# The rotated half of queries and keys: from a second matrix product to a VectorE lane shuffle

## The diff under test

The rotated weight columns, their matrix `turn`, and the two rotated products of each chunk are gone, in the attention stage as in the head. VectorE now reads a plain product's bank twice: once times the cosine, once by a stream shuffle that swaps the halves of each head's 8 lanes into a new tile `swapped`. The multiplication with the sine (its sign now in the constant) reads that tile, a step later, under a semaphore of its own. The plan keeps the step of the plain query and of the plain key, and all other steps; the bank is free for its next user when the shuffle is done. Functions of a path that is not run were also deleted.

```diff
 QKV_COL = 0
-ROT_COL = QKV_COL + 3 * DIM
-IN_COL = ROT_COL + 2 * DIM
+IN_COL = QKV_COL + 3 * DIM
...
+SWAPPED = [lane - lane % HD + (lane + HALF) % HD for lane in range(BLOCK)]
...
+    sin = sin * np.where(np.arange(P) % HD < HALF, -1.0, 1.0)[:, None]
...
-                act.wait_ge(turned_in, ROT)
-                copy(proj_t[:, :], bank[7][:, 2 * P:3 * P])
-                copy(w_hi[:, ROT_COL:IN_COL], bank[7][:, 0:2 * DIM]).then_inc(high_in, 1)
+                act.wait_ge(turned_in, PROJ)
+                copy(proj_t[:, :], bank[7][:, 0:P]).then_inc(high_in, 1)
...
-                for i in range(2):
-                    nc.tensor.matmul(bank[7][:, i * P:(i + 1) * P], raw_qkv[:, i, :], turn[:, :], start=True, stop=True)
-                last = tr(bank[7][:, 2 * P:3 * P], raw_proj[:, :], ident[:, :])
-                last.then_inc(turned_in, 1)
+                tr(bank[7][:, 0:P], raw_proj[:, :], ident[:, :]).then_inc(turned_in, 1)
...
-                dve.wait_ge(high_in, ROT)
-                v.tensor_tensor(w_lo[:, ROT_COL:IN_COL], bank[7][:, 0:2 * DIM], w_hi[:, ROT_COL:IN_COL], ALU.subtract)
...
             at["product"] = [step + 1 for step in self.qk]
-            at["sums"] = [at["product"][1], at["product"][3]]
+            at["swap"] = [step + 1 for step in at["product"]]
+            at["sums"] = list(at["swap"])
...
-        225, 225, 226, 227, 227, 228, 229, 229, 229, 230, 230), residual=232, norm2=(232, 234, 236), qk=(237, 238, 239,
-        240), value=(241, 241), norms=(243, 244), own=dict(xload=76, moments=106, power=112, take_xt=168,
+        225, 225, 226, 227, 227, 228, 229, 229, 229, 230, 230), residual=232, norm2=(232, 234, 236), qk=(237, 239), value=(241, 241), norms=(243, 244), own=dict(xload=76, moments=106, power=112, take_xt=168,
         take_low=199))),
...
         def qk_bank(job, i):
-            return scores[:, 2] if job.wide and i % 2 else side_bank(job)
+            return scores[:, 2] if job.wide and i == 0 else side_bank(job)
...
-                elif i >= 2 or job.twin and i >= 1:
-                    pe.wait_ge(turn_ready, 4 * job.chunk + i - 1)
-                col = (QKV_COL, ROT_COL, QKV_COL + DIM, ROT_COL + DIM)[i]
-                times_weights(qk_bank(job, i), col, xn2_t).then_inc(qk_made, 1)
+                elif job.twin and i == 0:
+                    pe.wait_ge(turn_ready, 2)
+                times_weights(qk_bank(job, i), QKV_COL + DIM * i, xn2_t).then_inc(qk_made, 1)
...
-            def rotary_product(job, i):
-                side, rotated = divmod(i, 2)
+            def rotary_product(job, side):
                 at = slice(job.half * CHUNK, (job.half + 1) * CHUNK)
-                dve.wait_ge(qk_made, 4 * job.chunk + i + 1)
...
-                dst = (turn_a, turn_b)[rotated]
-                v.tensor_tensor(dst[:, :], qk_bank(job, i), rope[:, i, at], ALU.mult).then_inc(turn_ready, 1)
+                v.tensor_tensor(turn_a[:, :], qk_bank(job, side), rope[:, 2 * side, at], ALU.mult)
+                v.stream_shuffle(swapped[:, :], qk_bank(job, side), SWAPPED).then_inc(turn_ready, 1)
+
+            def swapped_product(job, side):
+                at = slice(job.half * CHUNK, (job.half + 1) * CHUNK)
+                dve.wait_ge(turn_ready, 2 * job.chunk + side + 1)
+                v.tensor_tensor(turn_b[:, :], swapped[:, :], rope[:, 2 * side + 1, at], ALU.mult).then_inc(swap_ready, 1)
```

More of the change, by code:

```diff
@@ L126, in shape_constants @@
     c["spread"][0:2 * EXPERTS] = row % EXPERTS == wide // INTER
-    at = np.arange(P) % HD
-    c["turn"] = np.zeros((P, P), np.float32)
-    c["turn"][np.arange(P) - at + (at + HALF) % HD, np.arange(P)] = np.where(at < HALF, -1.0, 1.0)
     reach = np.array([REACH[h // GH] + 1 if h // GH < len(REACH) else 0 for h in range(HEADS)], np.float32)
@@ L243, in program @@
             raw_proj = tmp("raw_proj", [P, DIM])
-            turn = tmp("turn", [P, P])
             w1_t = tmp("w1_t", [LATENT, EXPERTS * INTER])
@@ L257, in program @@
             known = IN_COL + SHARED
-            UP, QKV, GATE, ROT, FOLD_IN, FOLD_OUT = range(1, 7)
+            UP, QKV, GATE, PROJ, FOLD_IN, FOLD_OUT = range(1, 7)
             fold_loads = [
@@ L274, in program @@
                 (raw_proj[:, :], io["L0_attn_proj_w"]),
-                (turn[:, :], consts["turn"]),
             ]
@@ L324, in _ @@
                 act.wait_ge(turned_in, QKV)
-                copy(w_hi[:, QKV_COL:ROT_COL], bank[4][:, 0:3 * DIM]).then_inc(high_in, 1)
+                copy(w_hi[:, QKV_COL:IN_COL], bank[4][:, 0:3 * DIM]).then_inc(high_in, 1)
                 act.wait_ge(turned_in, GATE)
                 copy(w_gate[:, 0:EXPERTS], bank[3][:, 0:EXPERTS]).then_inc(high_in, 1)
-                act.wait_ge(turned_in, ROT)
-                copy(proj_t[:, :], bank[7][:, 2 * P:3 * P])
-                copy(w_hi[:, ROT_COL:IN_COL], bank[7][:, 0:2 * DIM]).then_inc(high_in, 1)
+                act.wait_ge(turned_in, PROJ)
+                copy(proj_t[:, :], bank[7][:, 0:P]).then_inc(high_in, 1)
                 act.wait_ge(turned_in, FOLD_IN)
@@ L409, in _ @@
                 dve.wait_ge(high_in, QKV)
-                v.tensor_tensor(w_lo[:, QKV_COL:ROT_COL], bank[4][:, 0:3 * DIM], w_hi[:, QKV_COL:ROT_COL], ALU.subtract)
+                v.tensor_tensor(w_lo[:, QKV_COL:IN_COL], bank[4][:, 0:3 * DIM], w_hi[:, QKV_COL:IN_COL], ALU.subtract)
                 dve.wait_ge(rstd_ready[0], 1)
@@ L576 @@
         21, 24, 31, 47), spread=(40, 44, 52, 52), outs=(14, 14, 21, 21, 29, 29, 42, 42, 47, 47, 52, 52, 58, 60, 64, 64),
-        residual=73, norm2=(76, 87, 116), qk=(126, 128, 141, 143), value=(134, 134), norms=(157, 175),
+        residual=73, norm2=(76, 87, 116), qk=(126, 141), value=(134, 134), norms=(157, 175),
         own=dict(rectify=(8, 11, 15, 20, 26, 33, 44, 48), square=(8, 18, 22, 26, 29, 34, 44, 49), scale=(46, 49, 54,
-        60), exp_logits=6, take_coef=37, moments2=82, power2=85, take_xt2=121, take_low2=123, take_v=137, product=(138,
-        139, 151, 154), sums=(149, 161), high=(154, 171), low=(168, 173), square_qk=(154, 170), largest=(166, 188),
+        60), exp_logits=6, take_coef=37, moments2=82, power2=85, take_xt2=121, take_low2=123, take_v=137, product=(138, 151), swap=(139, 154), sums=(149, 161), high=(154, 171), low=(168, 173), square_qk=(154, 170), largest=(166, 188),
         statistics=-9, moments=-9, power=-9, take_xt=-9, take_low=-9, first=190, minus=201, cast=203, bias=203))),
@@ L583 @@
         77, 83, 89, 97, 104), spread=(97, 105, 113, 122), outs=(70, 73, 81, 83, 91, 91, 101, 102, 106, 106, 111, 111,
-        115, 116, 123, 124), residual=130, norm2=(133, 146, 154), qk=(164, 172, 177, 179), value=(184, 186), norms=(190,
+        115, 116, 123, 124), residual=130, norm2=(133, 146, 154), qk=(164, 177), value=(184, 186), norms=(190,
         201), own=dict(rectify=(56, 68, 72, 83, 88, 88, 105, 105), square=(65, 73, 80, 87, 98, 105, 105, 111),
         scale=(99, 104, 109, 123), exp_logits=42, take_coef=90, moments2=137, power2=142, take_xt2=154, take_low2=162,
-        take_v=189, product=(173, 173, 181, 188), sums=(179, 192), high=(183, 205), low=(188, 202), square_qk=(182,
+        take_v=189, product=(173, 181), swap=(173, 188), sums=(179, 192), high=(183, 205), low=(188, 202), square_qk=(182,
         188), largest=(198, 204), statistics=3, moments=16, power=21, take_xt=35, take_low=37, bound=207, minus=209,
@@ L596 @@
         hidden=(232, 233, 234, 235, 236, 242, 243, 246), spread=(242, 243, 245, 246), outs=(237, 239, 239, 243, 243,
-        243, 244, 244, 245, 245, 246, 247, 247, 247, 247, 248), residual=249, norm2=(250, 253, 253), qk=(255, 256, 257,
-        258), value=(259, 259), norms=(261, 262), own=dict(xload=134))),
+        243, 244, 244, 245, 245, 246, 247, 247, 247, 247, 248), residual=249, norm2=(250, 253, 253), qk=(255, 257), value=(259, 259), norms=(261, 262), own=dict(xload=134))),
     ("A", 4, dict(front=(0, 0, -1), norm=(236, 245, 247, 250), route=(252, 254, 256, 257, 259), coef=260,
         hidden=(250, 251, 252, 253, 254, 260, 263, 264), spread=(262, 263, 264, 265), outs=(255, 256, 257, 258, 259,
-        261, 263, 264, 265, 265, 266, 266, 266, 266, 266, 267), residual=267, norm2=(269, 272, 272), qk=(274, 275, 276,
-        277), value=(278, 278), norms=(280, 281))),
+        261, 263, 264, 265, 265, 266, 266, 266, 266, 266, 267), residual=267, norm2=(269, 272, 272), qk=(274, 276), value=(278, 278), norms=(280, 281))),
     ("A", 5, dict(front=(0, -1, 0), norm=(254, 259, 267, 269), route=(272, 272, 274, 275, 279), coef=279,
         hidden=(270, 271, 272, 273, 279, 282, 283, 284), spread=(281, 282, 283, 285), outs=(274, 274, 275, 275, 276,
-        277, 280, 280, 283, 285, 285, 286, 286, 287, 287, 287), residual=287, norm2=(289, 291, 291), qk=(293, 294, 295,
-        296), value=(297, 297), norms=(299, 300))),
```

(93 more changed lines are left out.)

## What the kernel has to compute

```python
def _rotate_half(t):
    t1, t2 = jnp.split(t, 2, axis=-1)
    return jnp.concatenate([-t2, t1], axis=-1)
...
qkv = (x @ qkv_w.T).reshape(B, N, 3, H, D).transpose(2, 0, 3, 1, 4)
q, k, v = (qkv[0], qkv[1], qkv[2])
...
q = q * cos + _rotate_half(q) * sin
k = k * cos + _rotate_half(k) * sin
attn = jnp.einsum('bhqd,bhkd->bhqk', q, k) * SCALE
```

## Where the time went without the edit

| | before |
|---|---|
| median of 3 runs | 751.51 us (750.61 to 752.77) |
| span of the profiled execution | 751.8 us |
| TensorE busy (PE) | 702.1 us, 93% |
| ScalarE busy (ACT) | 541.7 us, 72% |
| VectorE busy (DVE) | 439.2 us, 58% |
| GpSimd busy (POOL) | 203.1 us, 27% |
| chain that ended last | PE 71%, ACT 16%, DVE 5%, issue 4% |

### Its profile

The page is one execution under the profiler, slowest core; times in us unless marked ns, Lnnn a source line. Parts: engine busy times, 40 slices in busy tenths (PEclk is TensorE's granted clock), DMA queues, the critical chain, the costliest instruction groups (busy, mean ns, idle before and its releaser), DMA issues.

```text
span 751.8 us, 14135 instructions
## 1 busy us (share of the span) xinstructions
PE 702.1 (93%) x5396; PEld 378.7 (50%) x5396; DVE 439.2 (58%) x1164; ACT 541.7 (72%) x469; POOL 203.1 (27%) x174
## 2 busy tenths in 40 slices
PE   4997999999999999999999999999998999998986
PEld 3885554355445544455545445454453444542575
DVE  4568354855865857568477483465455444435544
ACT  3676477867777778778786787777877878778514
POOL 1114312433332332332323323223122222221310
PEclk8798599999999999999999999999999999999999
DMA  8013402121064331115123102042322000010100
GB/s 261 1 29 112 147 25 74 48 89 37 9 197 95 89 90 33 49 44 130 27 61 89 51 19 86 19 98 48 104 48 63 3 4 20 13 47 20 37 16 19
DMA packets 41005, 46.07 MB, mean 61 GB/s; under 512 B 9186, under 2 KB 27210, under 8 KB 40802
## 3 DMA queue, kind: packets, MB, share of 16 engines
q1 hardware_dynamic: 39058, 43.70, 21.1%
q10 hardware_dynamic: 1872, 1.39, 0.6%
HBM read 25.48 MB, written 19.32 MB: 60 GB/s over the span
## 4 chain that ended last, share of the span: by engine, by line
PE 71%; ACT 16%; DVE 5%; issue 4%; POOL 1%; POOLq 0%; DVEq 0%; ACTq 0%
PE f_acc L1064 19%; ACT weights L1437 14%; PE f_bank_o L1202 14%; PE f_scores L1043 13%; PE f_bank_h L1014 12%; PE f_bank_h L1096 2%; PE f_bank_c L1180 2%; PE f_acc L1202 1%; PE f_scores L1014 1%; PE f_bank_h L1237 1%; DVE f_xn L1539 1%; PE f_bank_c L1144 1%; PE f_bank_c L1155 1%; PE f_bank_c L1146 1%; PE f_bank_h L1103 1%
## 5 line engine op out<-in xcount | busy, mean ns | idle before, releaser
L1437 ACT ACTIVATE weights<-f_scores 128x2048 f32<-128x2048 f32 (+6 forms) x220 | 400.1, 1819 | 115.5 <-PE f_scores L1043 112.7
L1064 PE MATMUL f_acc<-weights,v_res 128*9 128x512 f32 (+7 forms) x1920 | 233.7, 564 | 0.2
L1202 PEld LDWEIGHTS f_bank_o<-w_out,f_hid 128*128 128x128 f32 x928 | 120.6, 192 | 74.4 <-issue 63.9
L1202 PE MATMUL f_bank_o<-w_out,f_hid 128*128 128x128 f32 x928 | 137.5, 286 | 2.1 <-ACT f_hid L1356 0.9
L1043 PE MATMUL f_scores<-q_op,k_full 25*128 25x512 f32 (+10 forms) x1344 | 117.2, 391 | 18.4 <-ACT weights L1437 13.8
L1838 DVE TENSOR_TENSOR weights<-weights,ediag 128x512 f32<-128x512 f32 x128 | 91.2, 714 | 58.8 <-ACT weights L1437 57.8
L1476 POOL TENSOR_TENSOR f_hid<-f_hid,f_relu 128x512 f32<-128x512 f32 x52 | 75.0, 1443 | 144.7 <-DVE f_hid L1703 143.8
L1043 PEld LDWEIGHTS f_scores<-q_op,k_full 25*128 25x128 f32 (+1 forms) x1344 | 57.1, 185 | 82.5 <-ACT weights L1437 54.1
L1476 POOL TENSOR_TENSOR f_hid<-f_relu 128x512 f32<-128x512 f32 x52 | 58.5, 1127 | 130.9 <-ACT f_relu L1350 130.9
L1014 PE MATMUL f_bank_h<-xn_t,w_hi 128*128 128x512 f32 x224 | 83.9, 456 | 0.7 <-ACT f_relu L1350 0.7
L1703 DVE TENSOR_TENSOR f_hid<-f_relu,f_bank_c 128x512 f32<-128x512 f32 x54 | 37.0, 685 | 66.1 <-PE f_bank_c L1180 35.6
(11 more groups left out here) (245 smaller groups left out, 751.2 us busy)
## 6 DMA issues: line engine op xcount, KB each, us to landing
q_parts<-f_parts SPq DMA_DIRECT2D x24, 256.0 KB, 3.1
k_parts<-f_parts SPq DMA_DIRECT2D x24, 256.0 KB, 3.6
q_op<-q_parts SPq DMA_DIRECT2D x48, 96.0 KB
k_full<-k_parts SPq DMA_DIRECT2D x48, 96.0 KB
o_scratch<-f_o_out SPq DMA_DIRECT2D x124, 18.0 KB
x_ln<-in_L_attn_x_dram SPq DMA_DIRECT2D x8, 256.0 KB, 3.1
rope<-const_rope SPq DMA_DIRECT2D x1, 2048.0 KB, 11.0
x_scratch<-f_res SPq DMA_DIRECT2D x8, 256.0 KB, 2.4
```

Of the source, the lines that this page charges most:

```text
L1064: last = nc.tensor.matmul(acc[BLOCK * j:BLOCK * j + VW, 0:cols], v_res[:, c // HALVES, kt, col:col + VW], weights[:, n % WEIGHTS, j, at:at ...
L1202: last = nc.tensor.matmul(made[:, t * P:(t + 1) * P], hid[:, m, t * P:(t + 1) * P], w_out[:, m, :], start=(m == 0 and t == (2 * side if jo ...
L1437: nc.scalar.activation(weights[:, n % WEIGHTS, :, cols], scores[:, :, cols], ACT.Exp).then_inc(exps_done, 1)
```

## A guess before measuring

Each attention step was taken to last the longer of the scores-and-exponential loop and TensorE's work between scores. Gains of 2.6 us (attention) and 1.0 us (head), less 0.5 us, gave 3.1 us: 748.4 us, range 743.5 to 752.5.

## Measured

Slower: a run takes 0.52% more time than it did.

The changed kernel took 756.10 us (median of 12 runs, 752.95 to 759.18) against 752.14 us of the kernel before in runs side by side (12 runs, 748.80 to 756.15): a ratio of 1.0052, 95% interval 1.003 to 1.0075. It is slower, where 748.4 us was forecast, and the time lies outside the range. The profiled execution is one of the longer ones of the changed kernel: it took 758.49 us, and its span is 756.7 us.

The account below looks back on a forecast made before the run.

Parts of the forecast that it names:

- An attention step that loses a rotated product's matmuls can win 0.33 us, about 2.6 us in all.: Attention stage: steps fall from 2.75 to 2.42 us, then the exponential ends them; about two thirds of twelve products gain.
- The head gains 1.0 us, because a rotated product of 1.01 us stands on its chain.: Head: four rotated products go, one of 1.01 us on the chain; 1.0 us gain counted, nothing for the turned weights.
- A shuffle takes about as long as the multiplication, 0.69 us, and adds 11 us of VectorE work.: VectorE, whole kernel: sixteen added passes over 128x512, each taken at the multiplication's 691 ns, 11 us together.
- Most of that falls into idle time; 0.5 us for banks and diagonal products held up.: VectorE: busy 58% of the span, so most added work should fall into idle time; a loss of 0.5 us charged.
- The strongest way to the other side: a long shuffle, or a lower clock, about 755 us.: Shuffle much longer than the multiplication, or less busy TensorE granted a lower clock, stretching its steps; about 755 us; slower 0.13.

## Review

### Why the prediction was wrong

The main cause: VectorE's added passes landed on the two places where VectorE itself is waited for. In the head four shuffles of 0.73 us stand in a row of VectorE work that ends in attention's first scores; from the residual of the first job to the last pass of that row it took 16.16 us before and 19.02 us after, 2.9 us more. The shuffles alone, added to the kernel before, made it 2.2 us longer. In the attention stage, in job A6, the key's second multiplication and its sum came to stand ahead of the copy that frees the bank of the weighed sums, and TensorE waited 2.71 us for it where it had not waited before; behind that wait its granted clock fell to 0.66. The changed kernel took 1.0052 (1.003 to 1.0075) times as long as the kernel before. With the change undone in the head alone that was 1.0026 (0.9999 to 1.0052), with A6's key passes alone put back behind the copy 1.0037 (1.0016 to 1.0059), and with both 1.0012 (0.9989 to 1.0036). Only the last differs from the changed kernel by more than the noise; that each place has a part in the loss stands on the traces, where each stretch came back with its own edit, the head's in full and A6's in part. And sixteen shuffles added to the kernel before, with all of TensorE's work left in, made it 1.0054 (1.0031 to 1.0077) times as long, as much as the change did.

Point by point:

- *An attention step that loses a rotated product's matmuls can win 0.33 us, about 2.6 us in all.* Right, and a little low. The step it was read from went from 2.75 to 2.42 us. In the trace of the changed kernel with A6's key put back, eleven steps were 0.15 to 0.70 us shorter, 3.5 us together.
- *The head gains 1.0 us, because a rotated product of 1.01 us stands on its chain.* Wrong in sign; this is the first step that failed. A matrix product was taken off that chain and, for each of four products, a VectorE pass was put on it. The prediction had the chain's PE piece and didn't ask what VectorE did there: between 59 and 76 us of the kernel before it was busy 15.1 of 17 us. With the shuffles left out of the changed kernel the stretch was still 17.5 us, 1.4 us longer than before. Two pieces of its chain of waits were slow: the first product of A1's queries took 1.66 us on TensorE, in a stretch at a granted clock of 0.51, where it took 0.96 us in one at 0.80 before; and a sum on VectorE that mostly takes 0.69 us took 1.65 us while GpSimd worked beside it (1.11 us at most in the kernel before). Neither was tried on its own.
- *A shuffle takes about as long as the multiplication, 0.69 us, and adds 11 us of VectorE work.* Right, though no row had shown a shuffle: 0.74 us, and 10.8 us more busy time.
- *Most of that falls into idle time; 0.5 us for banks and diagonal products held up.* The second step that failed, by its size; the 0.5 us had no row behind it. Most of the work did fall into idle time, but what did not cost far more than 0.5 us: 1.9 us in three steps of the attention stage and 2.2 us in the head when the shuffles alone were added. A busy share of 58% says nothing of a pass that stands ahead of a copy for which TensorE is waiting: the copy in A6 ran at 407.50 us, behind the key's two passes at 405.57 and 406.28 us, where it had run at 405.76 us ahead of them.
- *The plan keeps all other steps*, as the text ahead of the prediction put it. That was not so: the sum's step is now taken from the second multiplication's, and in A6 the rotated key had stood two steps behind the plain one (in the other chunks of the stage one step). So the key's second multiplication and sum moved from step 332 to 331, ahead of the copy. With these two passes put back to 332 TensorE's wait fell from 2.71 to 1.38 us, and with the shuffles left out as well to 0.75 us. The shuffle makes 0.63 us of it; for what is left, TensorE lost the 0.9 us of the rotated key's product that stood just ahead of this place, and comes to the bank earlier. So here part of the work taken out could not become a gain.
- *The strongest way to the other side: a long shuffle, or a lower clock, about 755 us.* The time was near; of the mechanism the first half was not seen and the second is in part open. The shuffle isn't long, and added shuffles with TensorE's work unchanged cost as much as the change. But the mean granted clock was 0.972 in the runs of the changed kernel and 0.982 in those of the kernel before. In the kernel before, runs at a lower clock tend to be the longer ones: five at 0.974 took 755.4 to 756.9 us and ten at 0.990 749.0 to 750.1 us, though four at 0.976 took 750.6 to 752.2 us. So the clock may carry part of the loss. In A6 the lower clock came behind the waits (below). The shuffles alone cost time at an equal clock: three runs of the kernel before with them added, at 0.981, took 755.5 to 756.6 us, and 14 runs without them, at 0.981, 750.4 to 754.8 us. How much of the changed kernel's 4 us is the clock, and how much of that would come from less TensorE work without any wait, was not isolated.

What stays open: with both places undone the kernel should be 0.7 us faster than before by its trace, and its median was 1.5 us above the median of the kernel before. That is inside the interval; its granted clock was 0.979 against 0.981 in the mean, which may be why. Two smaller losses of the changed kernel, a wait of 0.9 us for the copy in job A3 and a step 0.4 us longer behind routing coefficients late in the same queue, were seen in the trace only, and not undone on their own.

### What to carry to other kernels

Before work is moved to an engine with idle time, look up where in its queue the new passes will stand and which instruction behind them another engine waits for; an in-order engine that is 58% busy can still be the one that is waited for at the place in question. Read the head of the kernel apart from its steady part, since the shuffle that was hidden in nine of twelve places between the steps cost 2.2 us there, over four of them. And when two instructions are merged into one, check which other steps were derived from the place of the one that is gone.

### What the runs showed of the hardware

A wait of TensorE cost more than its length here. In the changed kernel TensorE was busy 2.29 of 5 us from 405 us on, and in the next 5 us the granted clock was 0.66. The windows of 5 us of the kernel after (busy time of each engine, then the granted clock, the DMA share and GB/s):

```profile
405.00:410.00 5.00, 2.29 (x29) 1.66 (x28) 4.93 (x10) 1.75 (x2) 2.03 (x3) 1.00 0.06 11
410.00:415.00 5.00, 5.00 (x29) 2.62 (x27) 0.27 (x1) 3.08 (x3) 1.10 (x1) 0.66 0.53 157
```

For part of that time it had the lower of its two levels, 1.2 GHz: a set of scores at 410.40 us took 0.80 us, where the kernel before, at 1.00, took 0.51 us. With the wait cut to 1.38 us the clock stayed at 1.00 through this place, and the two steps around it, 4.2 us longer in the changed kernel, were 1.3 us longer. So of the 4.2 us there, some 2.8 us came with 1.3 us of wait. The other traces agree: behind waits of 2.07 us (shuffles left out) and 2.70 us (change undone in the head) the clock fell to 0.65 and 0.53 and the two steps were 5.0 and 5.5 us longer; with 0.75 us or less it stayed at 1.00.

The head shows a lower clock too, in a place where TensorE waits for VectorE. In every trace whose head has the shuffles or lacks the rotated products, the granted clock of 65 to 70 us was 0.50 to 0.52; in the kernel before, and with the change undone in the head, it was 0.80 to 1.00.
